# Input transfers read from matrices of their own, with the engines' instruction orders drawn up again, in an eight-core transformer kernel

### What is the reference?

```python
x = x + _L0_xattn_ref(_layernorm(x), ctx_1024, mask, W, b)            # one head
x = x + _L0_ffn_ref(_layernorm(x), Wg, bg, W1, b1, W2, b2)            # 8 experts, 128 -> 128, top 1, gelu
x = x + _L1_xattn_ref(_layernorm(x), ctx_1024, ctx_1024, ...)         # 16 heads of 64
x = x + _L1_ffn_ref(_layernorm(x), Wr, br, W1, b1, W2, b2, ln_w, ln_b)  # 8 experts, 128 -> 512, top 2, gelu
x = x + _L2_xattn_ref(_layernorm(x), ctx_1024, ctx_1024, ...)         # one head
x = x + _L2_ffn_ref(_layernorm(x), U1, V1, b1, U2, V2, b2)            # low rank, gelu
x = x + _L3_xattn_ref(ctx_1024, _layernorm(x), mask, ...)             # 8 heads, keys from context and x
x = x + _L3_ffn_ref(_layernorm(x), ...)   # self attention of 16 heads of 8, then 8 experts, 128 -> 512, top 1, relu
```

### What was edited?

Up to now the small inputs lay side by side in one matrix `small` and the four weights of the second cross attention in one matrix `l1`; each transfer took a range of columns. Now each transfer reads a whole matrix of its own. Destinations, sizes, queues and the sequence of transfers stay; the inputs are declared in another sequence. The four strings of `ORDER` are new: each has the same letters in another arrangement, so no step is added or dropped.

```diff
--- before.py
+++ after.py
@@ -87,19 +87,19 @@
 
 
 ORDER = {
-    "pe": ("ccacbabcacaccccacaacacaccbdacdbcaccabcacabaababbbabeebbbababeebbbafababfbaaffaaababbabbabbbbabbabbbb"
-           "abbaabacbcacbabcaccabbccabbabaabbbbababbaaabaabbfafaffaaebebeebababbabffaffabaabeebeebbbabbaabaaabaa"
-           "ababaabaaabbabab"),
-    "act": ("abcababdaacabacaccccacaccbccaabbbeeababbbbeebdabfbabbfaffaabaabbbabbbabbbaabbacbacabcbbbbcaaaaabbabb"
-           "abbafbaafafaeebebbabbfabfaffaaabeeeebbbabaababaaababaab"),
-    "dve": ("abcabaaaccdadcdacabaccbcacabcdcaaebaabebbbbebbebbfebabfffaafababbabbbbabbabbaabacbababcacbabbbcbaaba"
-           "aaabbbfbbfaffaaeffaeaeeffefebbeebebabbaaffbffafaaffafeebeeebeeeabababaaabaabbabab"),
-    "pool": ("adccbcabadaabababacabbbacbccbbbbaabaabbabbaababbbabaabaa"),
+    "pe": ("ccacbabccaccaccacbaaaaccacacccbacadcabccbabaabbbabeebbbababeebbbafababfbafafadaababbabbabbbbabbabbbb"
+           "abbaababcacbcabacbacbccacbbabaabbbabbaabbaaabbbaffafafaaebebeebaabbbabffaffabaabeebbeebbbabaabaababa"
+           "aabaababaaababab"),
+    "act": ("acbababdaacabaaaccccaccbcacccabbebeababbbbeebabfbabbfaffaabaabbbabbbabbbaadbabbacacbbbcbbcaaaaabbabb"
+           "abbabfaaffaaeebebbabbfabfaffaaabeeebebbababaabaaababaab"),
+    "dve": ("abcaabacaadaaccdcabcacacbdcbacaebeacbabbbbebbebbfebabfffadafabbbabbbbaabbabbaabababcbacabbacbbcbaaba"
+           "aaabbfbbafbffaafeaaffefeeefebbeebebabbbffaaffafaaffafebeeeeeebebaabaabbaabaabaabb"),
+    "pool": ("ccacbaabaababacdbabbadcbabcbbbcbaababababbaabbabbbbaaaaa"),
 }
 
 
 
-def build(nc, mask0_d, mask3_d, small_d, rows_d, f0_d, l1_d, f1_d, l3_d, f3_d, out_d):
+def build(nc, x_d, first_d, mask0_d, second_d, l1k_d, f0_d, l1q_d, l1v_d, l1o_d, rows_d, rest_d, l3_d, f1_d, mask3_d, f3_d, out_d):
     with ExitStack() as ctx:
         def sb(name, shape, dt=F32):
             return ctx.enter_context(nc.sbuf_tensor(name, shape, dt))
@@ -1674,17 +1674,17 @@
 
         @block.sync
         def _(sp):
-            sp.dma_start(small[:, N_X:N_FIRST], small_d[:, N_X:N_FIRST]).then_inc(in_first, 16)
+            sp.dma_start(small[:, N_X:N_FIRST], first_d).then_inc(in_first, 16)
             sp.dma_start(mask0_i[:, :], mask0_d).then_inc(in_mask0, 16)
-            sp.dma_start(small[:, N_FIRST:N_SECOND], small_d[:, N_FIRST:N_SECOND]).then_inc(in_second, 16)
+            sp.dma_start(small[:, N_FIRST:N_SECOND], second_d).then_inc(in_second, 16)
             n = C1 * P
-            sp.dma_start(l1_w[:, n:2 * n], l1_d[:, n:2 * n]).then_inc(in_l1k, 16)
+            sp.dma_start(l1_w[:, n:2 * n], l1k_d).then_inc(in_l1k, 16)
             sp.dma_start(f0_w[:, :], f0_d).then_inc(in_f0, 16)
-            sp.dma_start(l1_w[:, 0:n], l1_d[:, 0:n]).then_inc(in_l1q, 16)
-            sp.dma_start(l1_w[:, 2 * n:3 * n], l1_d[:, 2 * n:3 * n]).then_inc(in_l1v, 16)
-            sp.dma_start(l1_w[:, 3 * n:4 * n], l1_d[:, 3 * n:4 * n]).then_inc(in_l1o, 16)
+            sp.dma_start(l1_w[:, 0:n], l1q_d).then_inc(in_l1q, 16)
+            sp.dma_start(l1_w[:, 2 * n:3 * n], l1v_d).then_inc(in_l1v, 16)
+            sp.dma_start(l1_w[:, 3 * n:4 * n], l1o_d).then_inc(in_l1o, 16)
             sp.dma_start(rows[:, :], rows_d.to_broadcast((P, N_ROWS))).then_inc(in_rows, 16)
-            sp.dma_start(small[:, N_SECOND:], small_d[:, N_SECOND:]).then_inc(in_rest, 16)
+            sp.dma_start(small[:, N_SECOND:], rest_d).then_inc(in_rest, 16)
             sp.dma_start(l3_w[:, :], l3_d).then_inc(in_l3, 16)
             n = E * N_WIDE // PARTS
             for i in range(PARTS):
@@ -1747,7 +1747,7 @@
 
         @block.scalar
         def _(act):
-            act.dma_start(small[:, 0:N_X], small_d[:, 0:N_X]).then_inc(in_x, 16)
+            act.dma_start(small[:, 0:N_X], x_d).then_inc(in_x, 16)
 
             def all_act(name):
                 for stage in streams[name]:
@@ -1829,8 +1829,8 @@
     f0 = experts(a["L0_ffn_W1"], a["L0_ffn_W2"], 1)[0]
     f1 = experts(a["L1_ffn_W1"].transpose(0, 2, 1), a["L1_ffn_W2"].transpose(0, 2, 1), 2)
     f3 = experts(a["L3_ffn_w1"], a["L3_ffn_w2"], 2)
-    l1 = np.concatenate([inner(a["L1_xattn_Wq"].reshape(C1, P, P)), a["L1_xattn_Wk"].T, a["L1_xattn_Wv"].T,
-                         inner(a["L1_xattn_Wo"].T.reshape(C1, P, P))], 1)
+    l1 = {"l1q": inner(a["L1_xattn_Wq"].reshape(C1, P, P)), "l1k": a["L1_xattn_Wk"].T, "l1v": a["L1_xattn_Wv"].T,
+          "l1o": inner(a["L1_xattn_Wo"].T.reshape(C1, P, P))}
     l3 = np.concatenate([a["L3_xattn_Wq"], a["L3_xattn_Wk"], a["L3_xattn_Wv"],
                          inner(a["L3_xattn_Wout"].reshape(C3, P, P))], 1)
 
@@ -1838,10 +1838,15 @@
         two = slice(i * T, (i + 1) * T)
         context = a["ctx_1024"][two]
         own = {"x": inner(a["x"][two]), "ctx": inner(context), "ctxT": context.transpose(2, 0, 1).reshape(P, NK)}
-        small = np.concatenate([pad({**pieces, **own}[name]) for name, _ in W_SMALL], 1)
+        def side_by_side(table):
+            return np.concatenate([pad({**pieces, **own}[name]) for name, _ in table], 1)
+
         return {
-            "mask0": a["mask_BxSxS2_ik0"][two].transpose(1, 0, 2).reshape(P, NK), "mask3": a["mask_BxS2_bk0"][two].reshape(1, NK),
-            "small": small, "rows": rows, "f0": f0, "l1": l1, "f1": f1, "l3": l3, "f3": f3,
+            "x": side_by_side(W_X), "first": side_by_side(W_FIRST),
+            "mask0": a["mask_BxSxS2_ik0"][two].transpose(1, 0, 2).reshape(P, NK),
+            "second": side_by_side(W_SECOND), "l1k": l1["l1k"], "f0": f0, "l1q": l1["l1q"], "l1v": l1["l1v"], "l1o": l1["l1o"],
+            "rows": rows, "rest": side_by_side(W_REST), "l3": l3, "f1": f1,
+            "mask3": a["mask_BxS2_bk0"][two].reshape(1, NK), "f3": f3,
         }
 
     nc = bacc.Bacc("TRN2", target_bir_lowering=False, num_devices=1)
```

### Where does the old version spend its time?

One profiled execution on the slowest core, in us unless ns is written; L12 is line 12 of the kernel. 1 busy time (PEld: TensorE's weight loads), 2 busy tenths in 40 slices (PEclk: granted clock), 3 DMA queues, 4 the chain that ended last, 5 costly groups with the idle time before them and its releaser, 6 DMA issues.

```text
span 183.2 us, 3785 instructions; the slowest of 8 cores (180.3 to 183.2 us)
## 1 busy us (share of the span) xinstructions
PE 162.0 (88%) x1380; PEld 143.4 (78%) x1380; DVE 105.5 (58%) x345; ACT 107.4 (59%) x333; POOL 29.2 (16%) x72
## 2 busy tenths in 40 slices
PE   0998897899889999999788799999779699999994
PEld 0977775678669999999675689788464579999994
DVE  0557498598798456122778745566798864221222
ACT  3065336686698636757645537683286956767570
POOL 1601003012335031000223110013211122000000
PEclk9999999999999999999999999999975999999999
DMA  5999999979920000000000000000000000000000
GB/s 144 256 235 253 285 342 345 353 268 330 390 100 4 0 2 4 0 0 4 0 0 5 0 0 0 5 0 2 4 0 0 0 4 0 4 2 0 0 4 29
DMA packets 2754, 15.44 MB, mean 84 GB/s; under 512 B 432, under 2 KB 1200, under 8 KB 1840
## 3 DMA queue, kind: packets, MB, share of 16 engines
q1 hardware_dynamic: 2592, 15.01, 25.6%
q10 hardware_dynamic: 144, 0.20, 0.3%
HBM read 15.07 MB, written 0.13 MB: 83 GB/s over the span
## 4 chain that ended last, share of the span: by engine, by line
PE 72%; DVE 10%; DMA 8%; ACT 4%; issue 2%; SPq 1%; POOL 1%; DVEq 0%
PE psum L496 17%; PE psum L482 16%; DMA l_w<-in_l 8%; PE psum L901 3%; PE psum L1188 3%; PE psum L1394 2%; PE psum L1210 2%; PE psum L1237 2%; PE psum L733 2%; PE psum L889 2%; PE psum L723 2%; PE psum L1403 1%; PE psum L895 1%; DVE small L568 1%; PE psum L266 1%
## 5 line engine op out<-in xcount | busy, mean ns | idle before, releaser
L555 ACT ACTIVATE ebuf<-psum,small 128x128 f32<-128x128 f32 x144 | 40.4, 380 | 15.8 <-PE psum L482 15.8
L496 PE MATMUL psum<-f_w,ebuf 128*128 128x128 f32 x288 | 37.9, 276 | 0.9 <-ACT cwT L541 0.9
L482 PE MATMUL psum<-xnT,f_w 128*128 128x128 f32 x288 | 37.4, 277 | 0.0
L496 PEld LDWEIGHTS psum<-f_w,ebuf 128*128 128x128 f32 x288 | 34.8, 192 | 1.5 <-issue 1.5
L482 PEld LDWEIGHTS psum<-xnT,f_w 128*128 128x128 f32 x288 | 34.6, 192 | 0.3 <-issue 0.2
L568 DVE SCALAR_TENSOR_TENSOR small<-psum,cw,small 128x128 f32<-128x128 f32 x32 | 11.0, 350 | 14.7 <-PE psum L496 14.0
L252 POOL TENSOR_TENSOR rstd<-ve,mhalf 128x1 f32<-128x1 f32 x18 | 9.9, 549 | 59.8 <-DVE ve L238 48.5
L568 DVE SCALAR_TENSOR_TENSOR moe<-psum,cw,moe 128x128 f32<-128x128 f32 x16 | 5.4, 350 | 9.7 <-PE psum L496 9.5
L396 PE MATMUL psum<-once 128*128 128x128 f32 x34 | 6.3, 341 | 4.7 <-DMA small<-in_small 4.7
L396 PEld LDWEIGHTS psum<-once 128*128 128x128 f32 x34 | 5.6, 249 | 4.7 <-DMA small<-in_small 4.7
L266 PE MATMUL psum<-small,xn 128*128 128x128 f32 x14 | 4.0, 295 | 5.6 <-DVE xn L247 5.6
(11 more groups left out here) (232 smaller groups left out, 325.3 us busy)
## 6 DMA issues: line engine op xcount, KB each, us to landing
f_w<-in_f SPq DMA_DIRECT2D x4, 2048.0 KB, 35.4
l_w<-in_l SPq DMA_DIRECT2D x4, 512.0 KB, 13.9
small<-in_small SPq DMA_DIRECT2D x1, 1458.5 KB, 19.9
f_w<-in_f SPq DMA_DIRECT2D x1, 1024.0 KB, 10.1
l_w<-in_l SPq DMA_DIRECT2D x1, 1024.0 KB, 22.7
rows<-in_rows SPq DMA_DIRECT2D x1, 320.0 KB, 15.6
small<-in_small SPq DMA_DIRECT2D x1, 216.0 KB, 4.7
small<-in_small ACTq DMA_DIRECT2D x1, 192.0 KB, 3.9
```

The lines of the kernel that those rows point to most:

```text
L482: ins = pe.matmul(s.hidden(k), s.w1(k // M.fc, k % M.fc), tok(xnT, s.t), start=True, stop=True)
L496: ins = pe.matmul(s.y_at(e), s.h_at(e, c), s.w2(e, c), start=(c == 0), stop=(c == M.fc - 1))
L555: act.activation(s.h_at(k // M.fc, k % M.fc), s.hidden(k), M.func, bias=W(M.b1)[:, k:k + 1]).then_inc(hT_ready[t], 1)
```

### How long did it take before?

| | before |
|---|---|
| time, median of 3 | 185.1 us (184.95 to 186.29) |
| profiled execution | 185.11 us, span of the slowest core 183.2 us |
| spans of the 8 cores | 180.3 to 183.2 us |
| busy: TensorE matmul, VectorE, ScalarE, GpSimd | 162.0, 105.5, 107.4, 29.2 us |
| read from HBM | 15.07 MB |
| chain that ended last | TensorE 72%, VectorE 10%, DMA 8%, ScalarE 4% |

### Did it help?

The edit cost 1.0% of the run time.

| | before | after |
|---|---|---|
| time, median | 185.05 us | 187.05 us (186.63 to 187.42) |
| ratio, 95% interval | | 1.0101 (1.0077 to 1.0125) |
| profiled execution, span of the slowest core | 185.11 us, 183.2 us | 187.42 us, 185.4 us |
| spans of the 8 cores | 180.3 to 183.2 us | 182.0 to 185.4 us |
| busy: matmul, VectorE, ScalarE, GpSimd | 162.0, 105.5, 107.4, 29.2 us | 161.7, 105.2, 106.9, 29.1 us |

The changed kernel is 1% slower, with the same busy time on every engine to within 0.5 us. (In some executions of some of these kernels one die ran at a lower granted clock and the time was over 12 us longer; such times are left out everywhere.) The busy times by stretches, core 3 after the change, stand against the earlier trace rows; the columns behind the stretch are TensorE matmul, weight load, VectorE, ScalarE, GpSimd, granted clock, DMA share and GB/s.

What follows compares the result with a forecast made beforehand. TensorE was taken to bound the kernel, busy 162.0 of 183.2 us. The terms summed as 185.1 - 0.5 - 0.3 - 0.4 = 183.9 us, with a range of 181.2 to 186.3 us.

Steps and rivals of the forecast that it cites:

- TensorE's idle time alone can be won: Whole kernel: no matmul is added or removed, so only idle time counts: 1.28 us in 10-20 us, 1.57 us in 20-30 us.
- The transfers land at most 1 us earlier: First 20 us: separate matrices keep 4 KB rows but make them adjacent, so landings come at most 1 us earlier.
- Two expert rounds ahead of the value projection fill the wait for its weights, 0.5 us won: Before the value projection: two of tile A's second expert matmul rounds stand in the 0.98 us idle; half counted, 0.5 us.
- The last fillers hide an eviction, 0.3 us won: Ahead of the key projection: the last 1.06 us of filler pairs hide a transpose's evictions, about 0.3 us won.
- Later hand-overs, 0.4 us won: Later in the kernel: of 5.6 us TensorE waits in four places for the normalised x, 0.4 us is won.
- The strongest way to the other side, 187.3 us: Second round, waiting for routing weights and activations, delays key and value chain 1.5 us; attention waits about 1 us; 187.3 us.

### Why was the prediction wrong?

The prediction was 183.9 us, between 181.2 and 186.3 us; measured were 187.05 us, 1.0% slower than before (ratio 1.0101, interval 1.0077 to 1.0125). The main cause is the new order of the first 36 us. With the old order of all four engines up to 36 us and everything else changed, the kernel took 184.62 us (ratio 0.9958, 0.9928 to 0.9988); with the new order there it takes 187.05 us. That is 2.4 us. The other two parts did not make the kernel slower: the new transfers under the old order took 184.74 us (0.9975, 0.9952 to 0.9998), and the new transfers with the new order behind 62 us only 184.26 us (0.9960, 0.9938 to 0.9983). With the new order up to 62 us only, it took 187.29 us.

Point by point:

- *TensorE's idle time alone can be won.* Right. The engine's busy time was 162.0 us before and 161.7 us after; what grew on the slowest core is the rest of its span, from 21.2 to 23.7 us. But the prediction looked only at how much idle time was there to be won, 1.28 us between 10 and 20 us and 1.57 us between 20 and 30 us, and not at how it had been kept that small.
- *The transfers land at most 1 us earlier.* Right in the median and on four cores, missed on the other four, where they landed 1.2 to 2.4 us sooner. The weights in question are the value weights of the second cross attention, not of the first as the prediction says. They were asked for at 3.5 us and landed 12.1 to 15.1 us later before, 12.3 to 12.8 us later after; the median of the cores went from 13.55 to 12.7 us, the latest from 15.1 to 12.8 us. The prediction called the DMA engines full in the first 20 us (the row says 0.76 in the first 10 us and 0.98 in the next) and took the 4 KB rows for what slows the early transfers. They are still 4 KB, and no run tested that. The rate of the first 20 us on core 3 did not rise either (205 and 248 GB/s before, 185 and 254 GB/s after): these weights came sooner, while the big piece of small inputs behind them landed 20.4 us after its issue instead of 19.9.
- *Two expert rounds ahead of the value projection fill the wait for its weights, 0.5 us won.* **This is the step that failed**, and its sign was wrong. The wait of 0.98 us is gone on core 3, but there were such waits on three cores only (0.85 to 1.01 us), and with the new transfers under the old order no core waited either (with the old order up to 36 us only, one core did, for 0.47 us). The value projection starts at 19.82 us in the median of the cores, 2.1 us later than before, though the weights have been there since 16.2 us. Behind it stands a chain that nothing shortens: values, three folds, four products with the output weights, each waiting for evictions of the one before. From the first fold to the last of those products it lasts 11.8 us before and 11.7 us after. All four rounds of tile A's experts are now done ahead of its first fold; before, two of them lay in its gaps. So the first fold came at 22.90 us where the layout alone gives 21.29 us (counted from the start of the key projection, 10.4 us against 8.4 us on every core of either profile), and the gaps stayed open: from the first fold to 37 us TensorE waits 0.75 + 0.74 + 0.76 + 1.15 = 3.40 us for ScalarE's evictions, before 0.32 + 0.76 + 0.51 + 0.44 = 2.03 us. That the early order as a whole is the cause is shown by putting it back; that the two rounds are the larger part of it is read from the timelines. Putting back the two rounds on TensorE alone shortened the way to the first fold by 0.22 us only, as TensorE then waited 0.37 us for VectorE, so the loss lies in the order of several engines and not in TensorE's string alone.
- *Where the 1.6 us ahead of the fold arise* was not in the prediction. From the start of the hidden part of tile A's experts to the first fold TensorE takes 7.01 us on core 4 with the new early order and 5.96 us with the old on the same layout: 1.05 us, as much as the two rounds. From the key projection to that hidden part it takes 3.36 us against 2.46 us: 0.9 us, with a wait of 0.69 us for the normalised tile. The key projection itself starts 0.34 us sooner in the median, which leaves 1.6 us. On core 3 of the changed kernel the key projection had been drawn forward by 0.70 us, to 12.48 us, and lost it in the same wait.
- *The last fillers hide an eviction, 0.3 us won.* Right in the key projection's start (13.18 to 12.48 us on core 3, 12.91 to 12.53 us in the median; there are five pairs of fillers, not four), worth nothing in the end, as that start was not what the next step waited for.
- *Later hand-overs, 0.4 us won.* Wrong in size. The waits for the normalised x rose from 5.6 us to 6.2 us on core 3, but 0.7 us of the 6.2 is the new wait ahead of tile A's experts; the others went from 5.6 to 5.5 us, 0.1 us won. With the old order up to 62 us, the new later order did not make the kernel slower; it won nothing that can be told from the layout's own gain. It made the stretch behind the third layer's first key product about 1 us longer in the median of the cores (137.3 to 138.2 us), while the core that takes longest there stayed within 0.2 us (138.8 and 138.6 us).
- *The strongest way to the other side, 187.3 us.* It named the right place: expert rounds ahead of the value projection hold back the key and value chain. Its mechanism was a wait for the turned routing weights of 1.5 us. That wait is 0.45 us in both kernels; what holds the chain back is the rounds' own 1 us of work and the order of the other engines around it. That its time came near is luck, and its terms, 1.5 and about 1 us on 185.1 us, give 187.6 us.
- *The clock* was left out. Behind the wait of 1.15 us (it ends at 35.7 us on core 3), three of the eight cores fall to a mean granted clock of 0.77 to 0.86 between 36 and 43 us (before the change 1.00 on all), and the eight records of tile B's hidden matmuls take 2.06 us instead of 1.14 us on core 3. From the last product with the output weights to the first key product of the third layer's attention such a core takes 12.2 us, the others 10.6 us. As the time is that of the slowest core, three slow ones are enough. The clock is not the whole loss: on the five cores where it did not fall there, that key product starts at 45.48 us in the median, against 43.86 us with the old order up to 36 us, so 1.6 us are lost without it. Nor are clock falls new: before the change five cores already had a clock of 0.83 to 0.89 between 125 and 140 us. The Trainium skill, "TensorE: Matmul & The Clock Gate", Part 1 on the clock gate, says that an idle array falls back from 2.4 to 1.2 GHz; by that rule, the trace agrees: with the old start joined to the new order behind 27 us, a wait of 2.57 us was followed by a stretch with a mean clock of 0.79 on core 3, and the clock fell on all eight cores. What decides which core falls at the same wait stays open, and how much of the 2.4 us the clock alone makes was not measured by a run of its own.

Two attempts to put back less than the first 36 us did worse than the change itself, and show that this order could not be put back piece by piece. With two expert rounds put back between the folds on TensorE alone the kernel took 189.13 us, though its first fold came no later; with the old order on all engines up to 27 us, 189.70 us, though the fold came at 21.18 us. In both the transpose of tile A's next normalisation stood ahead of the products with the output weights, and waited 1.26 and 2.57 us for a tile that was late now.

### What carries over to other kernels?

When engines work through fixed sequences, work of one stream placed ahead of a chain of dependent matmuls and evictions delays the whole chain, while the same work placed in the chain's gaps was free here (the chain lasts 11.8 us with two rounds in its gaps and 11.7 us without); look for the chain with a fixed length before looking at single waits. A wait for a transfer that only some cores have (0.85 to 1.01 us on three of eight here) is a poor reason to move about 1 us of other work in front of it on all of them. A sequence drawn up as a whole should be changed as a whole or up to a point where both versions have done the same steps and wait for the same things: a half-way mixture can be slower than either.

### What did the runs show of the hardware?

Reading a [128 x 1024] float32 block from a matrix of its own, instead of as columns of a matrix with rows of 16 KB, made it land sooner in the median of the cores, with the same 4 KB rows. On core 3 the four such blocks landed 8.2, 12.8, 15.1 and 15.8 us after their issue before, and 7.2, 11.4, 12.7 and 13.4 us after. The layout alone under the old order gives 6.1 to 7.4 us for the first of them against 7.2 to 8.2 us before, over all cores. For the value weights the median of the cores is 13.6 and 13.7 us in the two profiles with the old layout and 11.9 to 13.0 us in the seven with the new one; single cores overlap (12.0 to 15.4 us and 11.2 to 14.1 us). The Trainium skill, "DMA: Bandwidth & Descriptors", Latency and other measured facts, reports slower copies for rows a very large power of two apart (207 GB/s at 512 KiB, 103 GB/s at 4 MiB) and advises to pad the pitch or to lay tiles out contiguously. The contiguous blocks did land sooner here, but from a pitch of only 16 KB and with no higher total rate (205 and 248 GB/s in the first two 10 us before, 185 and 254 GB/s after), so no run shows that the same mechanism is at work.

The granted clock of TensorE fell on three of eight cores behind a wait of 1.15 us and on the others not, under the same program and the same waits. The new order with the old transfers, and the new order up to 62 us only, show the same wait and three fallen cores each. Behind a wait of 1.26 us (two rounds put back) it fell on four, behind one of 2.57 us (old order up to 27 us) on all eight.
